# The last chunk of a graph attention kernel: one product moved to ScalarE with a second transposed copy, and smaller steps for the last mask, copy and result rows

### What does this kernel compute?

```python
h = relu(layernorm(x))                       # x: 4096 x 128, adj: 4096 x 4096 of 0 and 1
logx = logmap0(h)
Wx = logx[:, 1:] @ W_gcn
h = logmap0(proj(expmap0([0, Wx]))) @ W_att
e = h @ a_att[:128] + (h @ a_att[128:]).T
att = softmax(where(adj > 0, e, -9e15), axis=1)
emb = proj(elu(att @ h))
out = x + expmap0(sigmoid(logmap0(emb)))
# expmap0: theta = norm(u[:, 1:]); [cosh(theta), sinh(theta) * u[:, 1:] / theta], then proj
```

### What does the change do?

In the last chunk TensorE transposes the first half twice, the second time into the `twin` area of another PSUM bank, and ScalarE makes z of that half from it, ahead of its two exponentials. VectorE makes only the z of the second half. The last mask block is made in two halves of 256 columns with a signal for each; ScalarE copies the first half of the sums by blocks of 128 columns, each with a signal. The second half of the result rows is scaled by ScalarE (a new phase 9) and added by one operation of VectorE. The result rows of chunk 2 are made one tile earlier than before (behind tiles 3 and 4 of the last chunk, in place of 4 and 5).

```diff
-    (3, 1): [(2, 0)], (3, 2): [(2, 1)], (4, 1): [(3, 0)], (4, 2): [(3, 1)], (4, 4): [(2, 7)], (4, 5): [(2, 8)],
+    (3, 1): [(2, 0)], (3, 2): [(2, 1)], (4, 1): [(3, 0)], (4, 2): [(3, 1)], (4, 3): [(2, 7)], (4, 4): [(2, 8)],
...
+        twin = acc[1][:, 0, 0:HALF // 2].rearrange("p (b d) -> p b d", d=D)
...  tail_vector, stage 0
                 for h, blocks in enumerate(halves_of):
+                    if h == 0 and not lean:
+                        continue
                     B = slice(blocks[0], blocks[-1] + 1)
                     step(eng.tensor_tensor(yo[:, B, :], Z[:, h, 0:n // 2, :],
-                                           s["rden"][:, B].to_broadcast([P, n // 2, D]), op=ALU.mult))
+                                           s["rden"][:, B].to_broadcast([P, n // 2, D]), op=ALU.mult), 1 if lean else 2)
...  tail_vector, stage 8
-            if 8 in stages:
+            if 8 in stages and lean:
                 result_rows(1)
+            elif 8 in stages:
+                eng.wait_ge(ta, ab + A["scaled"])
+                B = slice(n // 2, n)
+                step(eng.tensor_tensor(rows[:, B, 1:D], Eo[:, B, 1:D], rows[:, B, 1:D], op=ALU.add))
...  tail_scalar, phases 0, 1 and 9
-                    step(eng.activation(accSo[:, 0:n * P // 2], last_sums[0], ACT.Identity, bias=hmean[:, :]), 2)
+                    for b in halves_of[0]:
+                        step(eng.activation(accSo[:, b * P:(b + 1) * P], last_sums[0][:, b * P:(b + 1) * P],
+                                            ACT.Identity, bias=hmean[:, :]))
...
+                if not lean:
+                    eng.wait_ge(twin_done, 1)
+                    eng.wait_ge(td, vb + V["rden0"])
+                    for b in halves_of[0]:
+                        ins = eng.activation(yo[:, b, :], twin[:, b, :], ACT.Copy, scale=s["rden"][:, b:b + 1])
+                    step(ins)
...
+            if 9 in phases:
+                columns("F")
+                for b in halves_of[1]:
+                    ins = eng.activation(Eo[:, b, :], sigo[:, b, :], ACT.Copy, scale=s["F"][:, b:b + 1])
+                step(ins)
...  tail_tensor
                 for b in blocks:
+                    if b == 1 and split:
+                        eng.wait_ge(ta, ab + A["acc1"])
                     last = nc.tensor.transpose(Z_block(n, b), accS[:, (o + b) * P:(o + b + 1) * P], ident[:, :])
                 last.then_inc(tm, 1)
+                if h == 0 and split:
+                    for b in blocks:
+                        last = nc.tensor.transpose(twin[:, b, :], accS[:, (o + b) * P:(o + b + 1) * P], ident[:, :])
+                    last.then_inc(twin_done, 1)
...  mask_tile
+                    cuts = [HALF // 2, HALF // 2] if tile == LAST and b == NB - 1 else [CHUNK[c_i] * P]
...
+                    for n_cut, width in enumerate(cuts):
+                        I = slice(n_cut * width, (n_cut + 1) * width)
...
+                        if c_i == CHUNKS - 1:
+                            ins.then_inc(block_masked, 1)
...  the last chunk's matmuls
                 for h in range(2):
+                    if b == NB - 1 and h == 1:
+                        eng.wait_ge(block_masked, NB + 1)
```

More of the change, by code:

```diff
@@ L71 @@
 A = {n: i + 1 for i, n in enumerate(
-    ["acc0", "acc1", "e0", "e1", "q0", "ln1", "exp1", "ln_w", "ex", "ln_x", "sig0", "sig", "ssq0", "ln2", "exp2",
-     "exp_n", "exp_m"])}
+    ["acc0", "acc1", "z_act", "e0", "e1", "q0", "ln1", "exp1", "ln_w", "ex", "ln_x", "sig0", "sig", "ssq0", "ln2", "exp2",
+     "exp_n", "exp_m", "scaled"])}
 NV, NA = len(V), len(A)
@@ L98 @@
 SCALAR_ORDER += [(3, 3), (3, 4), (3, 5), (3, 6), (4, 0), (3, 7), (4, 1), (3, 8), (4, 2)]
-SCALAR_ORDER += [(4, phase) for phase in range(3, 9)]
+SCALAR_ORDER += [(4, phase) for phase in range(3, 10)]
 def build(nc, x, adj_t, weights, out):
@@ L251, in build @@
         half_copied = sem("half_copied")
+        twin_done = sem("twin_done")
         mm_done = sem("mm_done")
@@ L288, in _ @@
                 load_x(g)
-            eng.wait_ge(block_masked, NB)
+            eng.wait_ge(block_masked, NB + 1)
             for c in range(CHUNKS - 1):
@@ L585, in tail_scalar @@
                     B = slice(blocks[0], blocks[-1] + 1)
-                    step(eng.activation(Eo[:, B, :], Eo[:, B, :], ACT.Exp))
+                    step(eng.activation(Eo[:, B, :], Eo[:, B, :], ACT.Exp), 2 if h == 0 and lean else 1)
             if 2 in phases:
@@ L631, in tail_scalar @@
                 step(eng.activation(s["en"], s["root2"], ACT.Exp, scale=TAIL_ROOT))
-                step(eng.activation(s["ren"], s["root2"], ACT.Exp, scale=-TAIL_ROOT))
+                step(eng.activation(s["ren"], s["root2"], ACT.Exp, scale=-TAIL_ROOT), 2 if lean else 1)
+            if 9 in phases:
[3 more added lines that the diff above has]
+                step(ins)
         def tail_tensor(eng, n, o, counts, split=False):
@@ L840, in mask_tile @@
                     b = k * PER[c_i] + j
+                    cuts = [HALF // 2, HALF // 2] if tile == LAST and b == NB - 1 else [CHUNK[c_i] * P]
                     if tile in PIECES and j * PIECES[tile] % PER[c_i] == 0:
                         eng.wait_ge(piece_in[tile][j * PIECES[tile] // PER[c_i]], 16)
[L843 to L848, removed]
+                    for n_cut, width in enumerate(cuts):
+                        I = slice(n_cut * width, (n_cut + 1) * width)
+                        ins = eng.tensor_scalar(out=by_block(masks, tile % MASKS, c_i)[:, j, I],
+                                                in0=by_block(raw, tile % SLOTS, c_i)[:, j, I],
+                                                scalar1=0.0, scalar2=w_bf[:, b:b + 1], op0=ALU.is_gt, op1=ALU.mult)
+                        if c_i == CHUNKS - 1:
+                            ins.then_inc(block_masked, 1)
                 if c_i < CHUNKS - 1:
```

### What did one profiled run look like?

How to read it: one execution, slowest core, us unless ns; L and a number is a source line. 1 busy time by engine, 2 the same in 40 slices (tenths; PEclk the granted TensorE clock), 3 DMA queues, 4 the chain that set the end, 5 groups by cost and what they waited for, 6 DMA issues and landing times.

```text
span 184.0 us, 2821 instructions
## 1 busy us (share of the span) xinstructions
PE 148.8 (81%) x833; PEld 89.6 (49%) x844; DVE 129.3 (70%) x491; ACT 85.6 (47%) x344; POOL 60.0 (33%) x122
## 2 busy tenths in 40 slices
PE   0489999029999999999999999999989988888100
PEld 0379998024555655554444454444443437666000
DVE  0799994769999740079918859944979547696764
ACT  2147998239800000245692054594055288328470
POOL 4496000004888621004432623460000500760500
PEclk9999999855999999999999999999999999999755
DMA  4999999999999999999999999999999999994711
GB/s 129 328 270 213 216 214 210 213 213 213 214 216 213 214 213 214 215 213 214 212 216 212 215 215 214 214 215 214 212 213 215 212 213 216 209 204 92 309 57 59
DMA packets 11392, 38.07 MB, mean 207 GB/s; under 512 B 1264, under 2 KB 2160, under 8 KB 11376
## 3 DMA queue, kind: packets, MB, share of 16 engines
q0 software_dynamic: 9792, 33.56, 91.4%
q1 hardware_dynamic: 1440, 4.19, 6.2%
q10 hardware_dynamic: 144, 0.13, 0.3%
HBM read 69.34 MB, written 2.10 MB: 388 GB/s over the span
## 4 chain that ended last, share of the span: by engine, by line
PE 45%; DMA 27%; DVE 15%; ACT 9%; issue 3%; DVEq 0%; ACTq 0%
PE acc L1122 32%; DMA raw<-in_adj_t_dram 24%; PE spare L1109 3%; DMA xs<-in_x_dram 3%; DVE masks L843 3%; ACT acc L956 2%; PE Z L1071 2%; PE acc L1071 2%; PE acc L1157 2%; DVE masks L705 2%; PE acc L1062 2%; ACT E L570 1%; DVE z L713 1%; PE Z L1054 1%; ACT split L965 1%
## 5 line engine op out<-in xcount | busy, mean ns | idle before, releaser
L1122 PE MATMUL acc<-masks,split 128*128 128x512 bf16 x437 | 101.6, 384 | 4.3 <-DVE masks L843 3.6
L843 DVE TENSOR_SCALAR masks<-raw,w_bf 128x1024 bf16<-128x1024 bf16 (+1 forms) x160 | 59.9, 430 | 17.1 <-DMA raw<-in_adj_t_dram 13.4
L1122 PEld LDWEIGHTS acc<-masks,split 128*128 128x128 f16 x448 | 44.0, 102 | 54.2 <-DVE masks L843 6.0
L659 POOL DMA_DIRECT2D raw<-in_adj_t_dram x62 | 43.9, 729 | 73.5 <-DVE masks L843 65.7
L570 ACT ACTIVATE E<-y 128x127 f32<-128x127 f32 x59 | 17.3, 296 | 9.5 <-DVE y L402 9.4
L1157 PE MATMUL acc<-masks,split 128*128 128x256 bf16 x128 | 15.0, 273 | 1.6 <-DVE masks L843 1.5
L1157 PEld LDWEIGHTS acc<-masks,split 128*128 128x128 f16 x128 | 12.0, 98 | 4.4 <-DVE masks L843 3.0
L1020 ACT ACTIVATE hmean<-spare 128x1 f32<-128x1 f32 x1 | 0.2, 171 | 27.3 <-PE spare L1109 27.3
L386 DVE RECIPROCAL s_rden<-Z 128x4 f32<-128x4 f32 (+1 forms) x10 | 1.7, 172 | 14.0 <-PE Z L644 14.0
L1109 PEld LDWEIGHTS spare<-c_gr,H 128*128 128x128 f32 x64 | 10.2, 200 | 2.5 <-issue 0.3
L570 ACT ACTIVATION_READ_ACCUMULATOR E<-y 128x1 f32 x59 | 11.1, 188 | 0.0
(11 more groups left out here) (160 smaller groups left out, 163.5 us busy)
## 6 DMA issues: line engine op xcount, KB each, us to landing
raw<-in_adj_t_dram POOLq DMA_DIRECT2D x62, 512.0 KB, 33.2
xs<-in_x_dram SPq DMA_DIRECT2D x4, 512.0 KB, 7.4
out_dram<-xs SPq DMA_DIRECT2D x3, 512.0 KB, 3.6
raw<-in_adj_t_dram POOLq DMA_DIRECT2D x2, 256.0 KB, 45.6
raw<-in_adj_t_dram POOLq DMA_DIRECT2D x4, 128.0 KB, 46.3
out_dram<-xs SPq DMA_DIRECT2D x1, 256.0 KB, 2.0
out_dram<-xs SPq DMA_DIRECT2D x2, 128.0 KB, 1.8
masks<-in_weights_dram ACTq DMA_DIRECT2D x1, 128.5 KB, 5.2
```

The lines of the kernel that those rows point to most:

```text
L659: eng.dma_start(raw[:, tile % SLOTS, :], adj_t[tile]).then_inc(raw_in[tile % SLOTS], 16)
L843: ins = eng.tensor_scalar(out=by_block(masks, tile % MASKS, c_i)[:, j, :], in0=by_block(raw, tile % SLOTS, c_i)[:, j, :], scalar1=0.0, sca ...
L1122: ins = nc.tensor.matmul(sums[c_i][:, I], part[:, b, :], m[:, I], start=(part is hi and b == 0), stop=(part is lo and b == NB - 1))
```

### What were the times without the change?

| | before |
|---|---|
| median of three runs | 185.79 us |
| profiled execution: its time, its span | 185.87 us, 184.0 us |
| PE busy | 148.8 us (81%) |
| DVE busy | 129.3 us (70%) |
| ACT busy | 85.6 us (47%) |
| chain that ended last | PE 45%, DMA 27%, DVE 15%, ACT 9%, issue 3% |

### Did it help?

Change in run time: -0.14%.

| | before | after |
|---|---|---|
| median of 22 runs each | 185.75 us | 185.50 us (185.38 to 185.82) |
| profiled execution: its span | 184.0 us | 183.7 us |

The ratio of after to before is 0.9986, with a 95% interval of 0.998 to 0.9992: 0.25 us less, between 0.15 and 0.37 us.

A forecast was written before the change was run, and what follows sets the result against it. Behind the last mask block one serial chain of TensorE, ScalarE and VectorE was taken to bound the kernel. Half mask, block copy and z together gain 0.2 us, final rows nil: 185.79 - 0.2, about 185.6 us, range 185.2 to 186.0 us.

The forecast's parts named there:

- The sum: Whole kernel: 185.79 us less 0.2 us, about 185.6 us; chance 0.92 of a time within 0.5%.
- z on ScalarE: Last block's z and elu: VectorE sheds half of 0.75 us; second elu step ends near 172.75, not 172.96 us.
- strongest way to the other side: Block copies and z delay both exponentials by 0.4 us or more, last-row handover costs 0.1 us: 186.1 us.
- The half mask: Last block's mask in halves: first half out about 0.13 us earlier, TensorE ready to use it; gain 0.13 us.
- Rows a tile earlier: Chunk 2's result rows: VectorE starts the last blocks sooner, so TensorE is ready for the half mask; no separate size.
- The copy by blocks: ScalarE's copy of the first half's sums: cost up to 0.1 us; first half of Z 0.05 us earlier in sum.
- The last rows: Final result rows: ScalarE scaling, handover and one VectorE operation take 1.15 us against 1.13 us; gain nil.

### Why was the prediction right, and where its steps were not?

**The sum.** The forecast was 185.6 us, a gain of 0.2 us, "within 0.5%". Measured: 185.50 us against 185.75 us. The 0.2 us were taken off a median of three runs, 185.79 us; from the 185.75 us of 22 runs they would have given 185.55 us. The main cause is the move of z (the sums divided by their first column) from VectorE to ScalarE: with z of the first half put back on VectorE and all else kept, the stretch from ScalarE's copy of the sums to the end of the last row was 12.40 us, against 12.24 us with it on ScalarE, and counted from the start of the last mask it was 13.22 us, that of the kernel before, against 13.06 us; and with z moved alone the kernel took 185.57 us against 185.80 us, ratio 0.9985, where the whole change has 0.9986. The trace accounts for 0.16 us of the 0.25 us, and the near end of the interval of the measured gain is 0.15 us. The rest could lie in when the last data lands, but this varied between 168.27 and 168.61 us over single profiles, so it is not put down to any part of the change.

**z on ScalarE: right in size, wrong in its limit.** The forecast said that ScalarE's z and two exponentials would set the start of the second elu step. ScalarE was faster than that: counted from the start of the last mask the exponentials ended at 171.92 - 168.43 = 3.49 us, where the forecast had 172.25 - 168.56 = 3.69 us. The two z operations took 0.62 us, not 0.69, and the two exponentials 0.84 us, not 0.95: the 0.95 us of the kernel before held a wait for VectorE between them, as one exponential takes 0.42 us. The forecast's strongest way to the other side, ScalarE delaying both exponentials by 0.4 us or more, did not come about: from the copy on they ended after 2.67 us in place of 2.62 us. What held VectorE was its own semaphore count. In the changed kernel the count "z0" is reached only when the z of the *second* half is complete, because one operation now steps the count by two. So the elu step of the first half, whose inputs both came from ScalarE and were ready near 171.49 us, waited for an operation that it does not need, and started 0.52 us behind the start of it in place of 0.33 us. With that wait dropped, the stretch from ScalarE's copy to the last row fell from 12.24 to 12.02 us in the trace, though the kernel's time did not fall (median 186.31 us, its runs in two groups). So VectorE lost an operation of which 0.33 us were in its way, and a wait of 0.19 us took its place. The Trainium skill, page "VectorE: DVE Perf Modes", section "The DRAIN you can't avoid", reports of eight copies in a row that a semaphore after each cost nothing extra. The case here differs from that: with the wait the next operation started 0.52 us behind the one before it, without it 0.33 us, so the wait cost 0.19 us.

**The half mask: a miss.** The forecast gave it 0.13 us, on the ground that chunk 2's rows, made a tile earlier, would leave TensorE ready. Both halves of this failed. TensorE was not ready: the rows had to wait for GpSimd's F until 160.39 us, VectorE then fell behind by two tiles of masks, and TensorE ran 48 matmuls without a gap from 164.02 us and reached the last block at 168.84 us, 0.41 us behind the mask's start. And the half mask was not out 0.13 us earlier: 256 columns took 0.28 us, 512 took 0.35 us. With chunk 2's rows nearly left out TensorE did wait for the half mask, and started the last block 0.35 us behind the mask's start, 0.06 us sooner. The Trainium skill, page "VectorE: DVE Perf Modes", section "The TRN2 errata — SBUF-src ops pay a fixed extra latency per instruction", says that an operation of VectorE that reads SBUF pays a fixed extra cost per instruction. By these two durations 0.21 us of the mask's operation do not depend on the columns (an estimate: 0.28 us less the 0.07 us that 256 further columns add), so the trace agrees that a large part is fixed.

**Rows a tile earlier.** They still gave something: with them back in their place TensorE's last run of matmuls began at 165.82 us, and the copy started 0.88 us behind the last mask's start in place of 0.82 us. That is little more than the 0.04 us by which this distance differs between kernels that are alike up to there.

**The copy by blocks.** The forecast was a cost of up to 0.1 us, so that with the half mask's 0.13 us the first half of Z would come 0.05 us earlier. Two copies took 0.62 us against 0.47 us for one, and the reciprocal that reads the first half of Z came 1.05 us behind the start of the copy in place of 1.00 us: a cost of 0.05 us. With mask, copy and rows whole again the stretch behind the start of the copy was 12.18 us against 12.24 us, and the way to that start 0.90 us against 0.82 us: 0.02 us in sum for the three finer steps. Nearly all of the 0.08 us on that way lies between TensorE and ScalarE and not in the mask. In the kernel before the last block's four matmuls start at 168.98 us and the copy at 169.46 us, 0.48 us behind; in the changed kernel it is 168.84 and 169.25 us, 0.41 us. First the row of these matmuls in the kernel before, then its chain:

```profile
168.98 0.60 PE L1157 MATMUL acc<-masks,split 128*128 128x256 bf16 x4
```

```profile
169.38 0.02 issue
169.40 0.02 ACTq L574
169.41 0.05 issue
169.46 0.48 ACT accS L577
```

L574 is ScalarE's wait for these matmuls. This step of its queue and the 0.05 us behind it, 0.07 us in all, stand ahead of the copy in each of the three kernels with the whole copy; in the changed kernel, and in the four others that copy by blocks, the copy follows the matmul by an issue of 0.02 us alone. So the block copy started 0.07 us sooner behind the matmuls and, counted from its start, gave Z 0.05 us later, against a forecast of a pure cost. Mask and copy were split together in every kernel, so which of the two takes the step away is not shown.

**The last rows.** The forecast was 1.15 us for scaling the second half on ScalarE and adding it in one operation, against 1.13 us. It took 1.14 us: 0.69 us of ScalarE, a handover, and 0.42 us of VectorE. Nothing won, as said.

So the sum came out in part by luck. The z gave 0.13 to 0.16 us, about the 0.15 us that the forecast left for it, but behind another limit than the one named. For the rest of the change the forecast had 0.05 us in sum; the half mask's 0.13 us did not come and neither did most of the copy's cost of up to 0.1 us, and these two misses nearly cancelled. By the traces that rest is worth nothing (13.22 us with z put back, 13.22 us before) to 0.07 us (13.13 us with z moved alone, 13.06 us in the changed kernel).

**The second copy in another bank.** Whether ScalarE could read Z itself beside VectorE wasn't tried. The Trainium skill, page "PSUM — Partial Sum Buffer", section "PSUM bank collisions raise a hardware error", says that two engines may not access one bank in the same partitions at once, reads included; no run here shows it. What the second transposes cost is seen: they are two more matmuls between the two halves, and with them the reciprocal of the second half started 1.60 us behind the copy, without them 1.59 us.

### What carries over to other kernels?

When an operation moves to another engine, look again at each semaphore wait behind it: a count that is now stepped by a later operation keeps the consumer waiting for work it doesn't need, here 0.19 us of the 0.33 us that the move freed in the trace. Before you cut a producer's step in two, read both the fixed part of its duration (a half mask took 80% of a whole one) and whether the consumer is idle at that moment; a consumer that runs without a gap takes nothing from it. And compare small differences by distances within one trace, since single landings of data moved by up to 0.34 us, more than the whole gain; then read the scatter of a distance from kernels that are alike in it.

### What was not expected of the hardware?

With VectorE's wait ahead of the first elu step dropped, the profiled span was 183.4 us, but the runs fell into two groups some 1.2 us apart, with the time outside the span 0.3 to 0.4 us longer even in the shorter group. The cause is not shown: the kernels with z back on VectorE and with mask, copy and rows whole, too, had two runs of twelve each that were 1.1 to 2.3 us above their median. A shorter span is not yet a shorter time: 185.65 us with a span of 183.4 us stands beside 185.48 us with 183.7 us of the changed kernel.

ScalarE's copy followed the start of the last block's matmuls by 0.41 us (168.84 to 169.25) in the changed kernel, and by 0.48 us (168.98 to 169.46) in the kernel before, though the work between is the same two matmuls. The difference is the queue step of ScalarE (0.02 us) and the issue behind it (0.05 us); why it is absent with the copy by blocks stays open.
